# Second layer of a two-layer graph network: SyncE's plain stores, edge net's product six chunks ahead, nine component products in one VectorE operation from wider table rows

## The chip, the cores and the metric

The kernel is one program on one core of a Trainium2 chip. The metric is the device time of an execution in microseconds (us), lower is better.

## The reference

100,000 edges, sorted by their target node, join 3125 nodes of 160 features (64 scalars, 32 vectors of 3 components). Two layers add messages to the nodes; each starts with a layer norm and a ReLU. The change touches the second layer only. With h_s, h_v the projected node rows, per edge (all in float32):

```python
hid = silu(edge_scalars @ fc_w1 / 8)               # (E, 64)
w1, w2, w3, w4, w5 = split(hid @ fc_w2 / 8)        # 64, 64, 32, 32, 32 columns
es, ev = h_s[edge_src], h_v[edge_src]              # gathered rows
m_s1 = w1 * es * e0                                # e0, e1: the edge's 1 + 3 factors
m_s2 = w4 * einsum('eci,ei->ec', ev, e1) / 3       # dot product
m_v1 = (w2 * es)[:, :, None] * e1[:, None, :]
m_v2 = w3[:, :, None] * ev * e0[:, :, None]
m_v3 = w5[:, :, None] * cross(ev, e1[:, None, :]) / 2
agg  = segment_sum([m_s1, m_s2, m_v1, m_v2, m_v3], edge_dst) / 4   # 480 columns per node
```

The 480 columns of a node are then projected, gated and added to it.

## The kernel before

**Order of the work.** The first layer takes about the first 2230 us and a combining stage about 300 us more; both are untouched. The second layer's loop over the edges runs from about 2604 to 3711 us. Its edges go in 392 chunks of 256 (two groups, `G = 2`, of 128). Eight chunks (`Q1`) are a super, of which there are 49; four chunks (`Q`) are a quad. `loop_steps` writes each engine's queue: per chunk t a stage with the work of chunks at fixed distances from t. The semaphores of `LB` join the engines. Each engine works its own queue in order.

**One chunk.** GpSimd gathers the 160-column rows of `hid_tab` for both groups into one of eight slots of `gat1` (`gather1`, L739), three chunks ahead in its queue, once the products of the chunk four back are made (`LB["m"]`). TensorE makes the edge net's hidden part for a quad in one matmul (`fc`, L993) at t + 4, ScalarE applies silu (`hidden`, L1310) at t + 3, TensorE multiplies by `w_edge1` (`w1`, L1003, 224 columns for each group, two PSUM buffers `Wr`) at t + 2, and ScalarE scales the result by the four factors of the edge into `WS` (`weigh1`, L1328, eight operations a chunk) at t + 1. VectorE makes the 480 message columns `M` (two buffers) from `gat1` and `WS` in eight operations (`products1`, L1891 to L1900) and the one-hot matrix of the target places (`one_hots1`, L1865). TensorE adds the chunk into a window of 128 nodes with four weight loads and matmuls of 480 columns (`sc1`, L1018), at t - 1. A float32 matmul stands in the trace as two records.

**One super.** After its eight chunks ScalarE copies the window from PSUM to `agS` (`take_window`, L1339), and GpSimd adds it to `agg_tab` in device memory with an accumulating DMA (`add_mids`, which calls `add_rows`, L712), because two windows that follow each other share a node. SyncE loads per quad 256 KB of `e64` (`scalars1`, L599), per super the source indices (`places1`, L610) and the edge factors (`factors1`, L620). After the loop SyncE reads `agg_tab` back and the nodes are finished.

**Before the loop.** The projected nodes go from `TAB` to `hid_tab` in five DMAs of GpSimd's queue (L726), each for five tiles of 128 nodes. SyncE loads some hundred small constants at the program's start, `w_edge1` among them.

There is a second branch (`wide`), taken where a super's targets span over 128 nodes; these inputs don't take it.

## Time and profile before

| | |
|---|---|
| median of 3 runs | 3768.85 us (3767.3 to 3769.95) |
| profiled execution | 3771.15 us, span 3769.5 us |
| granted TensorE clock, mean | 0.975 |
| TensorE matmul busy | 3470.3 us (92%) |
| TensorE weight load busy | 2652.6 us (70%) |
| VectorE busy | 3409.4 us (90%) |
| ScalarE busy | 3056.4 us (81%) |
| GpSimd busy | 2526.4 us (67%) |
| DMA queue of GpSimd | 211.04 MB, 22.8% of 16 engines |
| DMA queue of SyncE | 202.83 MB, 17.0% of 16 engines |

The span is what the trace covers; the execution is 1.65 us longer. Busy time is a union of the instructions' durations. Instructions of one engine overlap in the records (a VectorE operation starts before the record of the one ahead has ended), so the price of an operation is read from start to start and not from its duration. All averages cover three stages; the rows of the loop itself stand in the section before the prediction.

### The profile page before, as it was taken

What the parts mean: (1) busy time and instruction counts of PE and PEld (TensorE: products, weight loads), DVE (VectorE), ACT (ScalarE), POOL (GpSimd) and SP (SyncE); (2) the same over time, 40 slices, a digit from 0 to 9 for tenths busy, and PEclk for the clock granted to TensorE, in tenths of its full rate; (3) what the DMA queues carried; (4) which work ended last, traced back from release to release, by engine and by line L of the source; (5) the groups of instructions that cost most, each with busy time, mean ns of one, the idle gap of its engine ahead of it and who ended that gap; (6) DMA issues with size and microseconds to landing.
All of it is one profiled execution on the core that took longest, in us unless ns stands there. A gap on an engine that the chain in (4) does not pass through costs nothing. (4 is left out here: it accounts for less than half of the span.)

```text
span 3769.5 us, 93890 instructions
## 1 busy us (share of the span) xinstructions
PE 3470.3 (92%) x21340; PEld 2652.6 (70%) x21340; DVE 3409.4 (90%) x10190; ACT 3056.4 (81%) x11217; POOL 2526.4 (67%) x2474
## 2 busy tenths in 40 slices
PE   4899999999999999999999939977999999999997
PEld 3888998889988899888998938875333333333335
DVE  5899999999999999999999978876999999999995
ACT  4789999899998999989999947756777878778774
POOL 1777777777777777777777701113777777777772
PEclk8999999999999999999999979997999999999999
DMA  4333333333333333333333349981333333333333
GB/s 111 92 95 99 95 98 98 95 98 96 98 98 95 98 97 97 98 95 99 97 97 97 96 162 278 274 232 52 96 95 96 94 95 95 97 94 96 94 94 116
DMA packets 311032, 414.62 MB, mean 110 GB/s; under 512 B 112692, under 2 KB 245684, under 8 KB 310708
## 3 DMA queue, kind: packets, MB, share of 16 engines
q0 software_dynamic: 127568, 211.04, 22.8%
q1 hardware_dynamic: 183396, 202.83, 17.0%
q8 instruction: 24, 0.39, 0.0%
q14 instruction: 44, 0.36, 0.0%
HBM read 312.70 MB, written 100.94 MB: 110 GB/s over the span
## 5 line engine op out<-in xcount | busy, mean ns | idle before, releaser
L672 POOL DMA_INDIRECT ACC<-src_tab,idx x784 | 837.3, 1068 | 312.9 <-issue 238.5
L739 POOL DMA_INDIRECT ACC<-hid_tab,idx x784 | 808.9, 1032 | 243.8 <-issue 242.9
L672 POOL DMA_INDIRECT TAB<-dst_tab,idx x784 | 779.6, 994 | 238.9 <-issue 238.9
L1145 ACT ACTIVATE MT<-TR 128x768 f32<-128x768 f32 x784 | 610.5, 861 | 3.6 <-PE TR L818 3.6
L868 PE MATMUL HP<-w_hv,MT 128*128 128x128 f32 x3136 | 520.7, 289 | 0.0
L843 PE MATMUL E<-w_mv,MT 128*128 128x128 f32 x3136 | 478.5, 275 | 0.0
L810 PE MATMUL W<-w_rbf,rbf 128*128 128x224 f32 x1568 | 394.7, 375 | 59.6 <-ACT TAB L1134 24.9
L843 PEld LDWEIGHTS E<-w_mv,MT 128*128 128x128 f32 x3136 | 438.5, 192 | 0.0
L1328 ACT ACTIVATE ACC<-TR,y 128x128 f32<-128x128 f32 (+1 forms) x1568 | 418.8, 551 | 8.5 <-PE TR L1003 8.4
L1328 ACT ACTIVATE TAB<-TR,y 128x128 f32<-128x128 f32 (+1 forms) x1568 | 414.0, 423 | 0.0
L868 PEld LDWEIGHTS HP<-w_hv,MT 128*128 128x128 f32 x3136 | 413.7, 192 | 0.0
L1018 PE MATMUL HP<-M,ohE 128*128 128x480 f32 x800 | 377.3, 595 | 20.6 <-DVE M L1900 20.0
L1018 PE MATMUL E<-M,ohE 128*128 128x480 f32 x768 | 359.0, 590 | 15.4 <-DVE M L1900 14.6
L841 PE MATMUL E<-w_ms,MT 128*128 128x168 f32 x1568 | 355.6, 308 | 3.9 <-DVE V L1592 3.1
L810 PEld LDWEIGHTS W<-w_rbf,rbf 128*128 128x128 f32 x1568 | 267.9, 191 | 116.0 <-ACT TAB L1134 52.3
L1003 PEld LDWEIGHTS TR<-w_edge,ACC 64*128 64x128 f32 x1568 | 119.7, 186 | 325.0 <-ACT TAB L1328 158.0
L818 PE MATMUL TR<-ident,SC 128*128 128x128 f32 x2352 | 322.5, 273 | 3.0 <-DVE SC L1550 3.0
L866 PEld LDWEIGHTS HP<-w_hs,MT 128*128 128x128 f32 x1568 | 236.0, 190 | 121.9 <-ACT MT L1145 119.7
L818 PE MATMUL TR<-ident,M 128*128 128x128 f32 x2352 | 321.6, 273 | 0.0
L866 PE MATMUL HP<-w_hs,MT 128*128 128x64 f32 x1568 | 301.2, 274 | 4.4 <-ACT MT L1145 4.4
L1134 ACT ACTIVATE TAB<-W,ACC 128x64 f32<-128x64 f32 x1176 | 298.5, 360 | 0.0
L1134 ACT ACTIVATE ACC<-W,ACC 128x64 f32<-128x64 f32 x1176 | 298.4, 359 | 0.0
(288 smaller groups left out, 8190.6 us busy)
## 6 DMA issues: line engine op xcount, KB each, us to landing
h_tab<-ACC SPq DMA_DIRECT2D x392, 160.0 KB, 2.1
SC<-h_tab SPq DMA_DIRECT2D x50, 640.0 KB, 4.7
TAB<-h_tab SPq DMA_DIRECT2D x48, 640.0 KB, 4.8
ACC<-in_e64T SPq DMA_DIRECT2D x98, 256.0 KB
ACC<-src_tab,idx POOLq DMA_INDIRECT x784
TAB<-dst_tab,idx POOLq DMA_INDIRECT x784
ACC<-hid_tab,idx POOLq DMA_INDIRECT x784, 3.6
agg_tab<-ACC POOLq DMA_DIRECT2D x49, 240.0 KB
```

The source lines that it names most:

```text
L672: pool.indirect_dma_start(tile[:, v.slot8, g, :], None, table.ap(), bass.IndirectOffsetOnAxis(ap=idx[:, v.sslot, c:c + 1], axis=0))\
L739: pool.indirect_dma_start(gat1[:, v.slot8, g, :], None, hid_tab.ap(), bass.IndirectOffsetOnAxis(ap=idx[:, v.sslot, c:c + 1], axis=0))\
L810: ins = nc.tensor.matmul(W1[:, 224 * g:224 * (g + 1)], rbf[:, v.sslot, v.place, g, :], w_rbf[:, :], start=True, stop=True)
L818: ins = nc.tensor.transpose(to[:, b * G + g, :], Mt[:, g, lo:lo + w], ident[:, :])
L841: nc.tensor.matmul(E1[:, 0, ES * g:ES * (g + 1)], MT[:, 0, g, :], w_ms0[:, :], start=True, stop=True)
L843: ins = nc.tensor.matmul(E1[:, 1, P * g:P * (g + 1)], MT[:, 1 + b, g, :], w_mv0[:, b, :], start=(b == 0), stop=(b == 1))
L866: nc.tensor.matmul(HP[:, S * g:S * (g + 1)], MT2[:, 0, g, :], w_hs0[:, :], start=True, stop=True)
L868: ins = nc.tensor.matmul(HP[:, P + P * g:P + P * (g + 1)], MT2[:, 1 + b, g, :], w_hv0[:, b, :], start=(b == 0), stop=(b == 1))
L1018: ins = nc.tensor.matmul(AG[v.sslot][:, 0:MW], ohE[:, v.slot, g, :], M[:, v.par, g, :], start=(v.place == 0 and g == 0), stop=(v.place == ...
L1134: ins = nc.scalar.activation(o[:, 160 + 64 * k:224 + 64 * k], w[:, 160:224], ACT.Copy, scale=y_at(v, g, 1 + k))
L1145: nc.scalar.activation(dst[:, 0:3].rearrange("p k g e -> p (k g e)"), tr[:, 0:3 * G, :].rearrange("p a e -> p (a e)"), ACT.Copy).then_inc( ...
L1328: ins = nc.scalar.activation(WS[v.slot][:, g, P * k:P * k + hi - lo], wg_[:, lo:hi], ACT.Copy, scale=y1[:, v.sslot, c:c + 1])
```

## The change

- `hid_tab` and `gat1` get rows of 224 columns: the 160 of before and, behind them, components 0 and 1 of the vectors once more. Each of the five table DMAs becomes two. A gathered row is 896 bytes instead of 640.
- `w_edge1` gets 32 more columns (a second copy of w5), so the matmul of `w1` has 256 columns, and six of the eight operations of `weigh1` take 160 columns instead of 128. Two more constants are loaded.
- In `products1` one product of 3 x 96 columns for each group makes all nine products of components; it stands in place of four (L1891 to L1894). The subtraction for the cross product (L1899) becomes two.
- GpSimd's accumulating add goes (outside `wide`). SyncE stores the window with a plain DMA (`store_mids`), at t - 13 of its queue, after a wait for the window's copy and one for the store before. The node that two windows share is carried over: in the last chunk of a super `sc1` waits for the copy of the super before and adds one more matmul, of 480 columns with one weight column (`shared1`), which puts the row of that node into row 0 of the window. VectorE copies that weight column once a super; two small operations at the start make `shared`.
- `fc` is moved from t + 4 to t + 6 in TensorE's queue, `scalars1` from t + 4 to t + 8 in SyncE's.

```diff
...
-        hid_tab = nc.dram_tensor("hid_tab", [NP, D], F32)
+        hid_tab = nc.dram_tensor("hid_tab", [NP, D + 2 * C], F32)
...
-        w_edge1 = sb("w_edge1", [P, 224])
+        w_edge1 = sb("w_edge1", [P, 256])
...
-        WS = [t[:, 1024 * i:1024 * (i + 1)].rearrange("p (g f) -> p g f", g=G) for t in (flat, tabf) for i in range(2)]
-        e64 = flat[:, 8400:9424].rearrange("p (b e) -> p b e", b=2)
-        hid = flat[:, 9424:10448].rearrange("p (b e) -> p b e", b=2)
+        WS = [t[:, 1280 * i:1280 * (i + 1)].rearrange("p (g f) -> p g f", g=G) for t in (flat, tabf) for i in range(2)]
+        e64 = flat[:, 8704:9728].rearrange("p (b e) -> p b e", b=2)
+        hid = flat[:, 9728:10752].rearrange("p (b e) -> p b e", b=2)
...
-        gat1 = flat[:, 5120:5120 + 8 * G * D].rearrange("p (b g f) -> p b g f", b=8, g=G)
+        gat1 = flat[:, 5120:5120 + 8 * G * (D + 2 * C)].rearrange("p (b g f) -> p b g f", b=8, g=G)
...
+        shared = sb("shared", [P, NS1])
+        shared1 = sb("shared1", [P, 2])
...
-        fA = sb("fA", [P, G, 3, C])
-        fX = sb("fX", [P, G, 3, 2, C])
+        f9 = sb("f9", [P, G, 3, 3 * C])
...
+                load(w_edge1[rs, 224:256], a["fc_w2"][:, 192:224])
...
+            def store_mids(v, total):
+                if v.place or v.wide or not inside(v, total):
+                    return
+                sp.wait_ge(LB["ev"], v.sup + 1)
+                sp.sem_inc(s_passed, 1)
+                if v.sup_past(1):
+                    sp.wait_ge(LB["add"], v.sup * 16)
+                    sp.sem_inc(s_passed, 1)
+                row = sp.value_load(basei[0:1, bass.ds(v.sup, 1)], min_val=0, max_val=NP)
+                sp.dma_start(agg_tab.ap()[bass.ds(row, P), :], agS[:, v.sslot, 0:MW]).then_inc(LB["add"], 16)
...
-                scalars1(t + Q, total)
+                scalars1(t + 2 * Q, total)
...
+                store_mids(t + -(Q1 + 5), total)
...
-                loop_steps(sp, Q1, sups, wide, Q1, 0, sp1)
+                loop_steps(sp, Q1, sups, wide, Q1, 6, sp1)
...
-                pool.dma_start(rows5.rearrange("(j p) f -> p j f", p=P), TAB[:, 5 * i:5 * (i + 1), :]).then_inc(s_tab1d, 16)
-            pool.wait_ge(s_tab1d, 80)
+                rows5 = rows5.rearrange("(j p) f -> p j f", p=P)
+                pool.dma_start(rows5[:, :, 0:D], TAB[:, 5 * i:5 * (i + 1), :]).then_inc(s_tab1d, 16)
+                pool.dma_start(rows5[:, :, D:D + 2 * C], TAB[:, 5 * i:5 * (i + 1), S:S + 2 * C]).then_inc(s_tab1d, 16)
+            pool.wait_ge(s_tab1d, 160)
...
-                ins = add_rows(v, total, LB, agg_tab, agS, MW, flying)
+                ins = add_rows(v, total, LB, agg_tab, agS, MW, flying) if v.wide else None
...
-                    ins = nc.tensor.matmul(Wr[v.par][:, g, 0:224],
+                    ins = nc.tensor.matmul(Wr[v.par][:, g, 0:256],
...
+                if v.place == Q1 - 1 and v.sup_past(1) and not v.wide:
+                    pe.wait_ge(LB["ev"], v.sup)
+                    nc.tensor.matmul(AG[v.sslot][0:1, 0:MW], shared1[:, v.sslot:v.sslot + 1], agS[:, 1 - v.sslot, 0:MW],
+                                     start=False, stop=False)
...
-                fc(t + 4, total)
+                fc(t + 6, total)
...
-            both(pe, lambda sups, wide: loop_steps(pe, Q1, sups, wide, 4, 1, stage1))
+            both(pe, lambda sups, wide: loop_steps(pe, Q1, sups, wide, 6, 1, stage1))
...
-                    act.wait_ge(s_tab1d, 80)
+                    act.wait_ge(s_tab1d, 160)
...
-                    wg_ = Wr[v.par][:, g, 0:224]
+                    wg_ = Wr[v.par][:, g, 0:256]
...
-                        lo, hi = (0, 96) if k == 0 else (96, 224)
+                        lo, hi = (0, 96) if k == 0 else (96, 256)
...
-                        ins = nc.scalar.activation(WS[v.slot][:, g, P * k:P * k + hi - lo], wg_[:, lo:hi], ACT.Copy,
+                        ins = nc.scalar.activation(WS[v.slot][:, g, D * k:D * k + hi - lo], wg_[:, lo:hi], ACT.Copy,
...
-            for lo, hi, f in ((0, 160, ws), (160, 192, ws * R3), (192, 224, ws * R2)):
+            for lo, hi, f in ((0, 160, ws), (160, 192, ws * R3), (192, 256, ws * R2)):
...
+            ch.step(TT(shared[:, 1:NS1], nbase[:, 0:NS1 - 1], nbase[:, 1:NS1], ALU.subtract))
+            ch.step(TS(shared[:, 1:NS1], shared[:, 1:NS1], nodecon[:, 0, 0:1], None, ALU.is_equal))
...
+                if v.place == 0 and v.sup_past(1) and not v.wide:
+                    nc.vector.tensor_copy(shared1[:, v.sslot:v.sslot + 1], shared[:, bass.ds(v.sup, 1)])
...
-                    return ax(gat1[:, v.slot8, 0, lo:lo + 1], (D, G), *dims)
+                    return ax(gat1[:, v.slot8, 0, lo:lo + 1], (D + 2 * C, G), *dims)
...
-                    return ax(WS[v.slot][:, 0, lo:lo + 1], (512, G), *dims)
+                    return ax(WS[v.slot][:, 0, lo:lo + 1], (4 * D, G), *dims)
...
-                dots = ch.count(TT(fA[:, :, :, :], feat(S, (C, 3), (1, C)), wgt(P + 64, (P, 3), (1, C)), ALU.mult))
-                TT(fX[:, :, 0:2, 0, :], feat(S, (C, 2), (1, C)), wgt(2 * P + 96, (P, 2), (1, C)), ALU.mult)
-                TT(fX[:, :, 0:2, 1, :], feat(S + C, (C, 2), (1, C)), wgt(P + 96, (P, 2), (1, C)), ALU.mult)
-                crosses = ch.count(TT(fX[:, :, 2], feat(S + 2 * C, (-2 * C, 2), (1, C)), wgt(P + 96, (2 * P, 2), (1, C)), ALU.mult))
-                ch.wait(dots)
-                nc.vector.tensor_reduce(Mt[:, :, 352:384], ax(fA[:, 0, 0, 0:1], (96, G), (1, C), (C, 3)), AX.X, ALU.add)
-                TT(mid(0, (64, 4), (1, 64)), feat(0, (0, 4), (1, 64)), wgt(0, (P, 4), (1, 64)), ALU.mult)
-                ch.wait(crosses)
-                TT(mid(384, (C, 3), (1, C)), fX[:, :, :, 0, :], fX[:, :, :, 1, :], ALU.subtract)
-                TT(mid(256, (C, 3), (1, C)), feat(S, (C, 3), (1, C)), wgt(64, (0, 3), (1, C)), ALU.mult).then_inc(LB["m"], 1)
+                def part(i, k, *dims):
+                    return ax(f9[:, 0, i, C * k:C * k + 1], (9 * C, G), *dims)
+                nine = ch.count(TT(f9[:, :, :, :], feat(S, (C, 3), (1, 3 * C)), wgt(D + S, (D, 3), (1, 3 * C)), ALU.mult))
+                TT(mid(0, (S, 4), (1, S)), feat(0, (0, 4), (1, S)), wgt(0, (D, 4), (1, S)), ALU.mult)
+                ch.wait(nine)
+                nc.vector.tensor_reduce(Mt[:, :, 352:384], part(0, 0, (1, C), (3 * C, 3)), AX.X, ALU.add)
+                TT(mid(384, (C, 2), (1, C)), part(1, 2, (3 * C, 2), (1, C)), part(0, 1, (3 * C, 2), (1, C)), ALU.subtract)
+                TT(mid(448, (1, C)), part(0, 2, (1, C)), part(2, 1, (1, C)), ALU.subtract)
+                TT(mid(256, (C, 3), (1, C)), feat(S, (C, 3), (1, C)), wgt(S, (0, 3), (1, C)), ALU.mult).then_inc(LB["m"], 1)
...
```

## Rows read from the trace of the kernel before

**Rows 1.** Busy time of each engine, instructions in brackets, in 100 us of the loop.

```profile
3000.00:3100.00 100.00, 93.81 (x305) 38.31 (x304) 95.02 (x324) 78.79 (x299) 78.44 (x76) 1.00 0.38 95
```

**Rows 2.** Weight loads in time: start, duration, engine, line, operation, idle before.

```profile
3012.57 0.19 PEld L1018 LDWEIGHTS E<-M,ohE 128*128 128x128 f32 x1 [0.21 <-issue]
3012.97 0.19 PEld L1018 LDWEIGHTS E<-M,ohE 128*128 128x128 f32 x1 [0.21 <-issue]
3013.86 0.30 PEld L1003 LDWEIGHTS TR<-w_edge,ACC 64*128 64x128 f32 x4 [0.70 <-ACT TAB L1328]
3014.44 0.30 PEld L1018 LDWEIGHTS E<-M,ohE 128*128 128x128 f32 x2 [0.28 <-DVE ohE L1865]
...
3016.25 0.30 PEld L1003 LDWEIGHTS TR<-w_edge,ACC 64*128 64x128 f32 x4 [0.70 <-issue]
...
3019.50 0.30 PEld L1003 LDWEIGHTS TR<-w_edge,ACC 64*128 64x128 f32 x4 [0.76 <-issue]
```

**Rows 3.** VectorE in time, one chunk.

```profile
3006.17 0.35 DVE L1891 TENSOR_TENSOR fA<-ACC 128x192 f32<-128x192 f32 x1
3006.43 0.29 DVE L1892 TENSOR_TENSOR fX<-ACC 128x128 f32<-128x128 f32 x1
3006.63 0.29 DVE L1893 TENSOR_TENSOR fX<-ACC 128x128 f32<-128x128 f32 x1
...
3007.32 0.69 DVE L1897 TENSOR_TENSOR M<-ACC 128x512 f32<-128x512 f32 x1
3007.92 0.36 DVE L1899 TENSOR_TENSOR M<-fX 128x192 f32<-128x192 f32 x1
...
3008.79 0.36 DVE L1891 TENSOR_TENSOR fA<-ACC 128x192 f32<-128x192 f32 x1
```

**Rows 4.** GpSimd in time, about one window's add.

```profile
3026.30 1.01 POOL L712 DMA_DIRECT2D agg_tab<-ACC  x1
3027.62 1.64 POOL L739 DMA_INDIRECT ACC<-hid_tab,idx  x1 [0.30 <-issue]
3029.56 0.99 POOL L739 DMA_INDIRECT ACC<-hid_tab,idx  x1 [0.30 <-issue]
```

**Rows 5.** The adds' line: duration min/median/max in ns, first and last start.

```profile
L712 POOL DMA_DIRECT2D agg_tab<-ACC x49: 983/1020/1031, 2646.4 to 3714.2; - x49
```

**Rows 6.** The gathers' line, in the same columns, and their landing.

```profile
L739 POOL DMA_INDIRECT ACC<-hid_tab,idx x784: 940/978/2031, 2607.8 to 3704.7; - x196
...
DMA to landing us min/median/max: 2.5/3.6/4.6
```

**Rows 7.** Waits from 2800 to 3600 us: total us, times, longest.

```profile
ACT ACC L1310 <- PE W L993: 161.1, 71, 3.6
PEld TR L1003 <- ACT TAB L1328: 129.3, 142, 1.1
...
DVE fA L1891 <- DMA ACC<-hid_tab,idx: 36.8, 58, 2.3
...
PE TR L1003 <- ACT TAB L1328: 22.7, 72, 0.3
```

**Rows 8.** SyncE's loads of `e64` in one super, in time.

```profile
3035.39 0.55 SPq L599 DMA_DIRECT2D ACC<-in_e64T  x1
...
3042.17 0.57 SPq L599 DMA_DIRECT2D ACC<-in_e64T  x1
```

**Rows 9.** The last table DMA and the first gather, in time.

```profile
2602.92 0.87 POOL L726 DMA_DIRECT2D hid_tab<-TAB  x1 [6.43 <-issue]
2607.81 1.06 POOL L739 DMA_INDIRECT ACC<-hid_tab,idx  x1 [4.02 <-issue]
```

**Rows 10.** Chain that ended last: last-but-one add, last window's copy, last add.

```profile
3698.83 3.97 DMA agg_tab<-ACC
...
3712.19 0.58 ACT ACC L1339
...
3714.18 3.98 DMA agg_tab<-ACC
```

**Rows 11.** DMA issues: count, size, median us to landing; a plain store of SyncE.

```profile
h_tab<-ACC SPq DMA_DIRECT2D x392, 160.0 KB, 2.1
```

**Rows 12.** SyncE's loads of `w_edge1` at the start, in time.

```profile
29.91 5.12 SPq L396 DMA_DIRECT2D w_edge<-in_fc_w  x8
```

## The prediction

> **What bounds the kernel now.** The change lives in the second layer's loop, so I first cut the busy view to 100 us of it [rows 1]. TensorE's matmuls are at 94%, VectorE at 95%, ScalarE and GpSimd at 79 and 78%. Four engines so close together say little; what each would need if it never waited says more. Per super of eight chunks:
>
> - The period first. 49 windows are added, the first at 2646.4 [rows 5], the last but one at 3698.83 [rows 10]: 1052.4 / 47 = 22.39 us.
> - TensorE, from weight load to weight load [rows 2]. From one chunk's L1003 to the next, with nothing between but its own work: 3013.86 to 3016.25, 2.39 us. With the quad's hidden product inside: 3016.25 to 3019.50, 3.25 us. Two of eight chunks have it: 6 x 2.39 + 2 x 3.25 = 20.8 us.
> - VectorE, from the first product of one chunk to that of the next [rows 3]: 2.62 us, eight make 21.0 us.
> - GpSimd. A gather takes 0.98 us and 0.30 to the next [rows 4, 6], 16 make 20.5 us. The add puts 1.32 us between two gathers and the gather behind it has 1.94 to the next instead of 1.28 [rows 4]: 22.5 us. That is the period. "Issue" as the releaser says that it hardly ever waits for data.
>
> So GpSimd is the longest now, and TensorE and VectorE stand idle for 1.6 and 1.4 us a super. What this idle time ends with [rows 7], per super of the 36 in that view: TensorE's weights wait for ScalarE's `WS` (129.3 us in the weight row, but only 22.7 as idle of the matmuls: 0.63 us a super); VectorE waits for a gather 36.8 us, 1.02 us a super; ScalarE waits for the hidden product 161.1 us, 4.5 us a super.
>
> **The change part by part**, per super.
>
> The add leaves GpSimd: 22.5 - 1.32 - 0.66 = 20.5 us. SyncE has room: it issues two `e64` loads and two small ones a super. Behind `store_mids`' wait for `ev` in its queue stand the next `e64` load and the next indices. The wait ends about when the super's last sum is copied, one chunk into the next super; the `e64` load behind it is used some nine chunks on, the indices some ten. I cost it at nothing. If that cover is gone, the gathers of a super start late, by up to a chunk, 2.6 us.
>
> `fc` two chunks earlier: ScalarE's 4.5 us of waiting for it goes, and with it TensorE's 0.63 us, which is its echo. TensorE's own work doesn't shrink. The one buffer `W1` is no new wait: `fc` needs the hidden part of the quad before, and `w1` of that same stage needs it too. The `e64` load was asked for one quad ahead and is now asked for two.
>
> VectorE. Start to start, a product of 192 elements takes 0.26 us, of 128 0.20, of 512 0.60 [rows 3]: about 1.06 ns an element over 0.065. Four operations go: 0.26 + 3 x 0.20 = 0.87. One of 576 comes: 0.67. L1899 (0.26) becomes 128 and 64 elements, 0.20 + 0.13. Net -0.13 us a chunk, 2.49 x 8 = 19.9, and the copy of one column about 0.1: 20.0 us. The wait for the nine products is covered by the 512-wide product set between.
>
> ScalarE: six of eight operations get 32 columns more. It is busy 78.79 us with 299 of them, 0.26 us each [rows 1]; between nothing and in proportion to the columns (0.26 x 0.25 x 6 = 0.40 us a chunk) it goes from 17.6 to at most 20.8 us. It stays the shorter one; cost on the path nothing.
>
> TensorE gets work, and this decides. (a) The carried row: one matmul of 480 columns in two records. A record of that shape has 0.40 us to the next [rows 2]: 0.81 us. Its one weight column isn't in this trace. Lower end 0.81, because 480 columns stream as before; upper end, with one weight load more in the open (the 0.1 us by which L1018's first two differ from its single ones, 0.30 against 0.19) on both sides, 1.0. I take 0.81. Its wait for `ev` is for a copy made six chunks earlier. (b) `w1` with 256 columns instead of 224: 0.58 us from L1003 to L1018 [rows 2]. Lower end: 32 columns at 0.40 / 480 = 0.83 ns, twice, as the two groups lie in different rows and start together: 0.05 us a chunk. Upper end, in proportion: 0.08. I take 0.05: 0.43 us. Sum 20.8 + 0.81 + 0.43 = 22.05 us, up to 22.5 by the upper ends.
>
> So the bound moves: GpSimd 20.5, VectorE 20.0, ScalarE at most 20.8, TensorE 22.05. What is late next is TensorE itself. Of the 1.9 us by which GpSimd falls, 1.24 are eaten by TensorE's new work. With 10% of room in all the others I leave TensorE 0.15 us of waits (it has 1.6 now): 22.2 us. The loop: (22.2 - 22.39) x 48 = -9.1 us.
>
> Outside the loop. The last window: add to landing 3.98 us and 1.4 from the copy's end to its issue [rows 10]; a plain store of SyncE lands in 2.1 [rows 11]: -1.9 us. `hid_tab` in ten DMAs: the last pair puts one DMA issue more, 0.87 plus 0.30, ahead of the first gather, which everything waits for [rows 9]: +1.2. Two constants at 5.12 / 8 = 0.64 us in SyncE's queue [rows 12]: between 0 and 1.3, since other work may hide them; +0.6. VectorE's two small operations at the start lie beside the first gathers.
>
> Sum: -9.1 - 1.9 + 1.2 + 0.6 = -9.2 us. Against its own execution: 3771.15 - 9.2 = 3761.95; that execution lay 2.3 us over the median, so the median goes from 3768.85 to 3759.6.
>
> **The rivals.**
>
> *The gathers grow late (slower).* A row has 896 bytes instead of 640. VectorE waits 1.02 us a super for gathers already [rows 7], although GpSimd is never kept waiting: a gather lands 2.5 us after its issue at best, 4.6 at worst [rows 6]. The bad ones fall together: 1.02 us of idle ahead of a product sit where `e64` comes in [rows 8], from 3035.39 and from 3042.17. If landing there grows with the bytes, 4.6 becomes 6.4, and VectorE waits 1.8 more: 20.0 + 1.0 + 1.8 = 22.8 us, over TensorE's 22.05. That is +0.4 x 48 = +17, about 3786. It decides once the two issues of a chunk's gathers and their landing exceed the three chunks between their release and their use, 3 x 2.76 = 8.3 us: 2 x 1.28 + 4.6 = 7.2 doesn't, 2.6 + 6.4 = 9.0 does. For it: two buffers of `M` let VectorE run less than a chunk ahead, so a late gather reaches TensorE. Against: the loads of `e64` no longer follow each other at once, and at TensorE's pace each chunk gives the gather 0.13 us more.
>
> [...] The price and the chance here go by the rows alone.
>
> *TensorE keeps its waits (slower).* Less the 0.63 us that `fc` frees, 0.95 us of its idle time stay on top of 22.05: 23.0 us, +29 + 0, about 3798. Against: those waits are mostly those of a loop held by GpSimd.
>
> *TensorE's additions are cheaper (faster).* If both hid in gaps between records, the floor would stay near 21.3 us with VectorE and ScalarE close behind: -1.1 x 48, about 3716. Against: the pace in the dense stretch is exactly the column count's.
>
> *It doesn't do what it says*: that the sum stays with GpSimd, in the branch that isn't taken here. Then nearly no change but TensorE's; negligible.
>
> **How the numbers follow.** Forecast (22.0 to 22.35 us a super, 3750 to 3768, predicted 3759.6): 0.57. Late gathers: 0.25 (3765 to 3788). TensorE keeps its waits: 0.12. Cheaper: 0.05. Else 0.01. The range 3748 to 3788 leaves out most of the last three, under 0.2. A measurement of this kernel can tell about 0.2% from no change, 7.5 us, so faster means under 3761.3: 0.38 of the forecast's 0.57, and the cheap case: 0.43. Slower, over 3776.4: the waits that stay, and 0.15 of the late gathers: 0.27. Same: 0.30.
>
> **What would show it.** The period of the stores of `agg_tab` near 22.2 us. TensorE: L1003 to L1003 near 2.44, one extra pair of 480-column records a super with 0.81 us, matmuls busy over 97% of the loop. VectorE: the nine products at 0.67 us start to start, idle time ended by TensorE (the buffer `M`) instead of the gather. GpSimd: idle time ended by VectorE's products. ScalarE: no wait for W of over 1 us. The prediction is wrong if VectorE's waits for gathers grow beyond 1 us a super, if the extra matmul takes over 1 us, or if TensorE shows waits of over 0.4 us a super.

## The result and the profile after

The median of six runs is 3788.95 us (3785.91 to 3797.46), against 3768.17 for the kernel before on the same chip: ratio 1.0056, 95% interval 1.0043 to 1.0069. The change costs 20.8 us; the forecast was a gain of 9.2.

The profiled execution took 3789.45 us, its span is 3787.8 us, 18.3 more than the span of before. The page's first part:

```profile
PE 3509.3 (93%) x21436; PEld 2649.6 (70%) x21436; DVE 3365.4 (89%) x9456; ACT 3133.5 (83%) x11217; POOL 2514.7 (66%) x2430
```

As intended, VectorE is busy for 44 us less and GpSimd for 12 us less. Busy time of each engine in 100 us of the loop and in 800, order as in [rows 1]:

```profile
3000.00:3100.00 100.00, 96.57 (x307) 37.89 (x306) 88.98 (x249) 84.65 (x293) 75.16 (x70) 1.00 0.40 116
...
2800.00:3600.00 800.00, 774.85 (x2450) 303.27 (x2448) 714.41 (x1995) 681.66 (x2345) 606.02 (x561) 1.00 0.40 116
```

Every engine has idle time again. I take the period from the first to the last chunk's message matmul (L1018, now L1040), 391 chunk steps, times eight: 22.40 us before (1094.8 us in all), 22.88 after (1118.3). The stores say the same, (3733.4 - 2636.9) / 48 = 22.84. In 800 us there are 35.0 supers, and TensorE's matmuls are idle for 25.15 us of them, 0.72 us a super.

What is idle waits for this (total us, times, longest, same 800 us; compare [rows 7]):

```profile
ACT ACC L1350 <- PE TR L1020: 109.4, 140, 2.5
POOL ACC L756 <- DVE M L1926: 51.1, 103, 1.0
DVE f L1920 <- DMA ACC<-hid_tab,idx: 45.9, 27, 2.7
DVE f L1920 <- PE HP L1040: 19.7, 34, 0.8
...
PE HP L1040 <- DVE M L1926: 14.8, 12, 1.5
PE E L1040 <- DVE M L1926: 10.2, 9, 1.5
```

TensorE's idle time is now 14.8 + 10.2 us in 21 pieces of up to 1.5 us, all for VectorE's products (`M`), and VectorE's is for gathers: 45.9 us in only 27 pieces, up to 2.7 us. Before it was 36.8 us [rows 7]. GpSimd itself now waits for VectorE as well. The gathers' two lines (durations min/median/max in ns; then issue to landing), beside [rows 6]:

```profile
L756 POOL DMA_INDIRECT ACC<-hid_tab,idx x784: 940/948/2192, 2602.6 to 3720.9; - x196
...
DMA to landing us min/median/max: 2.7/4.2/6.2
```

The median issue is no longer than before (948 ns, 978 before), but the mean is 1082 ns instead of 1032, and 53 of 784 issues take over 1.6 us (17 before).

The landings can't be compared this way. A landing is counted from the start of the issue, and both traces hold it for only 98 of the 784 gathers: those of one place in the super, the sixth chunk before and the third after. So the 4.6 us of [rows 6] is not the worst of that kernel. VectorE's waits tell of other places. In the kernel before, 72 of the 73 chunks that wait for a gather start over 5 us after their second gather started, at most 6.28:

```profile
3398.43 1.07 POOL L739 DMA_INDIRECT ACC<-hid_tab,idx  x1 [0.30 <-issue]
3399.81 0.95 POOL L739 DMA_INDIRECT ACC<-hid_tab,idx  x1 [0.30 <-issue]
...
3406.09 0.36 DVE L1891 TENSOR_TENSOR fA<-ACC,TAB 128x192 f32<-128x192 f32 x1 [0.81 <-DMA ACC<-hid_tab,idx]
```

Landings of 6 us were there before the change. The timelines show one late chunk (start, duration, engine, line, operation, in brackets idle time and releaser), GpSimd first, then VectorE:

```profile
2999.62 1.11 POOL L756 DMA_INDIRECT ACC<-hid_tab,idx  x1 [0.30 <-issue]
3001.59 1.63 POOL L756 DMA_INDIRECT ACC<-hid_tab,idx  x1 [0.85 <-DVE M L1926]
3003.52 2.18 POOL L756 DMA_INDIRECT ACC<-hid_tab,idx  x1 [0.30 <-DVE M L1926]
3006.01 0.95 POOL L756 DMA_INDIRECT ACC<-hid_tab,idx  x1 [0.30 <-DVE M L1926]
```

```profile
3001.05 0.74 DVE L1920 TENSOR_TENSOR f<-ACC,TAB 128x576 f32<-128x576 f32 x1
3001.72 0.68 DVE L1921 TENSOR_TENSOR M<-ACC,TAB 128x512 f32<-128x512 f32 x1
3002.32 0.36 DVE L1923 TENSOR_REDUCE M<-f 128x64 f32<-128x192 f32 x1
...
3002.93 0.35 DVE L1926 TENSOR_TENSOR M<-ACC,TAB 128x192 f32<-128x192 f32 x1
3003.20 0.41 DVE L1891 TENSOR_TENSOR ohE<-E,dstf 128x256 f32<-128x256 f32 x1
3003.54 0.74 DVE L1920 TENSOR_TENSOR f<-ACC,TAB 128x576 f32<-128x576 f32 x1
3004.20 0.68 DVE L1921 TENSOR_TENSOR M<-ACC,TAB 128x512 f32<-128x512 f32 x1
3004.80 0.36 DVE L1923 TENSOR_REDUCE M<-f 128x64 f32<-128x192 f32 x1
...
3005.69 0.42 DVE L1891 TENSOR_TENSOR ohE<-E,dstf 128x256 f32<-128x256 f32 x1
...
3011.04 0.76 DVE L1920 TENSOR_TENSOR f<-ACC 128x576 f32<-128x576 f32 x1 [1.71 <-DMA ACC<-hid_tab,idx]
```

The gather of 3003.52 starts with the nine products of 3003.54, takes 2.18 us and ends where the one-hots begin, at 3005.69. The one before starts 0.54 into that same sequence of VectorE, takes 1.63 and ends at the same point of it (3003.20). Of all gathers 38 last 2.17 to 2.19 us, and each starts within 0.02 us of a nine-product operation (one more lasts 2.11 and starts 0.06 behind one); 14 last 1.63 or 1.64 and start 0.54 behind one. The next `e64` load is issued at 3004.34, the slow gather's issue ends at 3005.70, and its chunk starts only at 3011.04, 5.3 us later, after VectorE has stood for 1.71 us. This is the pattern of nearly all of the 27 waits: 20 of them, 41.9 of the 45.9 us, are for a chunk with a gather of over 2.1 us, at the two places of eight beside whose gathers the `e64` loads are issued, and the chunk starts 4.8 to 5.5 us after its last issue ended. The other seven have late landings without such a gather and come to 3.9 us (my own count over the trace). TensorE's `M` runs dry behind it at 3013.46:

```profile
3008.96 0.70 PE L1020 MATMUL TR<-w_edge,ACC 64*128 64x256 f32 x4
3009.59 1.88 PE L1040 MATMUL E<-M,ohE 128*128 128x480 f32 x4
3011.40 0.70 PE L1020 MATMUL TR<-w_edge,ACC 64*128 64x256 f32 x4
3013.46 1.85 PE L1040 MATMUL E<-M,ohE 128*128 128x480 f32 x4 [1.36 <-DVE M L1926]
...
3019.17 0.97 PE L1037 MATMUL E<-ACC,shared 128*1 128x480 f32 x2
3020.07 1.88 PE L1040 MATMUL E<-M,ohE 128*128 128x480 f32 x4
3024.32 0.70 PE L1020 MATMUL TR<-w_edge,ACC 64*128 64x256 f32 x4
3027.61 0.70 PE L1020 MATMUL TR<-w_edge,ACC 64*128 64x256 f32 x4
```

These rows also price TensorE's own work: a chunk 2.44 us (3008.96 to 3011.40), with `fc` 3.29 (3024.32 to 3027.61), the carried row 0.90 (3019.17 to 3020.07). 6 x 2.44 + 2 x 3.29 + 0.90 = 22.12 us a super is its floor in this kernel; 22.88 is 0.76 over it. Before, the same sum gives 20.8.

The end of the chain is as forecast, the plain store takes 2.21 us where the add took 3.98 [rows 10]:

```profile
3731.97 0.58 ACT ACC L1361
3733.42 2.21 DMA agg_tab<-ACC
3736.13 5.76 DMA ACC<-agg_tab
```

### The profile page after: what moved, and what is told of

Same layout as the page of the kernel before. It is cut to its first block and busy times, and to the rows that moved or that the text cites. A ratio compares the mean times of both kernels' runs of the same rounds, so it can differ in the third digit from the quotient of the medians.

```text
span 3787.8 us, 93356 instructions
## 1 busy us (share of the span) xinstructions
PE 3509.3 (93%) x21436; PEld 2649.6 (70%) x21436; DVE 3365.4 (89%) x9456; ACT 3133.5 (83%) x11217; POOL 2514.7 (66%) x2430
## 5 line engine op out<-in xcount | busy, mean ns | idle before, releaser
L756 POOL DMA_INDIRECT ACC<-hid_tab,idx x784 | 848.3, 1082 | 275.2 <-issue 199.7
L1350 ACT ACTIVATE ACC<-TR,y 128x160 f32<-128x160 f32 (+1 forms) x1568 | 446.4, 397 | 159.8 <-PE TR L1020 159.8
L1350 ACT ACTIVATE TAB<-TR,y 128x160 f32<-128x160 f32 (+1 forms) x1568 | 449.9, 435 | 0.8 <-PE TR L1020 0.6
L1040 PE MATMUL HP<-M,ohE 128*128 128x480 f32 x800 | 378.2, 596 | 27.7 <-DVE M L1926 27.7
L1040 PE MATMUL E<-M,ohE 128*128 128x480 f32 x768 | 360.1, 592 | 14.6 <-DVE M L1926 14.6
```

What stands on the lines that cost most here:

```text
L756: pool.indirect_dma_start(gat1[:, v.slot8, g, :], None, hid_tab.ap(), bass.IndirectOffsetOnAxis(ap=idx[:, v.sslot, c:c + 1], axis=0))\
L1040: ins = nc.tensor.matmul(AG[v.sslot][:, 0:MW], ohE[:, v.slot, g, :], M[:, v.par, g, :], start=(v.place == 0 and g == 0), stop=(v.place == ...
L1350: ins = nc.scalar.activation(WS[v.slot][:, g, D * k:D * k + hi - lo], wg_[:, lo:hi], ACT.Copy, scale=y1[:, v.sslot, c:c + 1])
```

## The experiments

Three edits recur. "Stores" is SyncE's store with the carried row, "lead" is `fc` at t + 6, "wide rows" is all on the 224-column table. The table has the median in us, the ratio to before with its 95% interval, the period as above, the number of this loop's gathers with an issue of over 1.6 us (called slow), and the longest landing on record. That last column rests on samples: one place of the super in before, changed, e2, f1 and f3, two to five places in the others, none where it is blank. Only equal places can be compared.

| kernel | us | ratio | period | over 1.6 us | landing |
|---|---|---|---|---|---|
| before | 3768 | 1 | 22.40 | 17 | 4.6 |
| changed (stores, lead, wide rows) | 3788.95 | 1.0056 (1.0043 to 1.0069) | 22.88 | 53 | 6.2 |
| e1 stores and lead | 3741.38 | 0.9931 (0.9914 to 0.9947) | 21.90 | 3 | 6.4 |
| e2 wide rows and lead | 3802.32 | 1.0096 (1.0079 to 1.0112) | 22.83 | 22 | 7.4 |
| e3 wide rows and stores | 3814.25 | 1.0126 (1.0109 to 1.0143) | 23.30 | 1 | 6.0 |
| e4 changed, gathers of 640 bytes | 3793.11 | 1.0073 (1.0049 to 1.0097) | 22.93 | 62 | |
| f1 changed, gathers six ahead | 3754.10 | 0.9966 (0.9952 to 0.9980) | 22.12 | 33 | 6.2 |
| f2 changed, one-hots between | 3772.72 | 1.0012 (1.0002 to 1.0021) | 22.50 | 0 | 6.5 |
| f3 changed, `e64` spread | 3752.86 | 0.9963 (0.9949 to 0.9977) | 22.15 | 33 | 3.1 |
| f4 changed, no carried row | 3735.33 | 0.9911 (0.9895 to 0.9928) | 21.88 | 16 | |
| g1 e1, gathers ahead, `e64` spread | 3730.73 | 0.9903 (0.9886 to 0.9920) | 21.74 | 37 | 4.4 |
| g2 before, gathers six ahead | 3773.23 | 1.0010 (1.0001 to 1.0020) | 22.39 | 15 | 4.1 |
| g3 stores alone | 3772.70 | 1.0015 (1.0005 to 1.0024) | 22.58 | 2 | 6.3 |
| g4 lead alone | 3793.63 | 1.0066 (1.0049 to 1.0083) | 22.88 | 25 | 6.4 |
| i1 changed, four products | 3764.36 | 0.9986 (0.9976 to 0.9995) | 22.28 | 13 | |
| i2 before, `e64` spread | 3769.98 | 0.9999 (0.9989 to 1.0008) | 22.45 | 19 | 4.6 |
| i3 lead, `e64` spread | 3761.94 | 0.9977 (0.9967 to 0.9986) | 22.16 | 7 | 3.9 |

### Which part costs the time

**e1** takes the wide rows back:

```diff
-        hid_tab = nc.dram_tensor("hid_tab", [NP, D + 2 * C], F32)
+        hid_tab = nc.dram_tensor("hid_tab", [NP, D], F32)
-        w_edge1 = sb("w_edge1", [P, 256])
+        w_edge1 = sb("w_edge1", [P, 224])
...
-                nine = ch.count(TT(f9[:, :, :, :], ...
+                dots = ch.count(TT(fA[:, :, :, :], ...   # and the three others of before
```

> The change without its wide rows: SyncE's stores with the carried row, and the edge net's product six chunks ahead; gathers of 640 bytes, four component products and a 224-column edge matmul as before. Theory A (late gathers of wide rows cost the time): TensorE's own work is 20.8 + 0.90 (the carried row as the changed kernel shows it) = 21.7 us a super, gathers land as before, the period falls to 21.8 to 22.1 us, 15 to 30 us faster than before. Rival B (TensorE's added work costs the time, whatever the gathers do): the changed kernel has 1.34 us of it and this one 0.90, so it would lie at two thirds of the way: 10 to 16 us slower than before.

It is 47.6 us faster than the changed kernel and 27 faster than before, inside theory A's 15 to 30. Its 800 us and its wait for gathers, beside 45.9:

```profile
2800.00:3600.00 800.00, 793.95 (x2559) 317.27 (x2558) 777.39 (x2669) 665.45 (x2451) 603.80 (x585) 1.00 0.34 97
...
DVE fA L1915 <- DMA ACC<-hid_tab,idx: 7.0, 7, 1.4
```

What comes with the wide rows makes the change slow: the longer gathers, the nine products in one or the wider matmul. Of the 47.6 us, 0.38 x 49 = 19 are TensorE's own work (22.12 against 6 x 2.39 + 2 x 3.25 + 0.90 = 21.74). The rest goes with the waits for gathers. It is not that they land sooner here: 103 of e1's 392 recorded landings are over 5 us, up to 6.4. But only three issues are over 1.6 us, and so nearly all of these gathers still come in time.

**e2** lets GpSimd add again, as before, and leaves the carried row out.

```diff
-                ins = add_rows(v, total, LB, agg_tab, agS, MW, flying) if v.wide else None
+                ins = add_rows(v, total, LB, agg_tab, agS, MW, flying)
...
-                store_mids(t + -(Q1 + 5), total)
```

> The change without SyncE's stores: wide rows, nine products in one, 256-column edge matmul, product six chunks ahead; GpSimd adds the windows as before and there is no carried row. Theory A (late wide gathers): VectorE's waits for gathers grow over the 1.0 us a super of before, and GpSimd with its 22.5 us still carries the adds, so 22.6 to 23.2 us a super, 10 to 40 us slower. Rival B (TensorE's own work): 21.2 us of it, under GpSimd's 22.5, so within 5 us of before.

13 us slower than the changed kernel, so the period is as theory A had it. GpSimd is full again with the add, and VectorE waits for gathers more than in any other kernel (800 us):

```profile
DVE f L1896 <- DMA ACC<-hid_tab,idx: 77.7, 67, 2.1
```

**e3** puts `fc` back to t + 4 and `scalars1` to t + Q.

```diff
-                scalars1(t + 2 * Q, total)
+                scalars1(t + Q, total)
-                fc(t + 6, total)
+                fc(t + 4, total)
-            both(pe, lambda sups, wide: loop_steps(pe, Q1, sups, wide, 6, 1, stage1))
+            both(pe, lambda sups, wide: loop_steps(pe, Q1, sups, wide, 4, 1, stage1))
```

> The change with the product four chunks ahead and e64 one quad ahead, as before; all the rest as changed. Theory A: the late gathers stay; the e64 loads follow each other at once again, and ScalarE waits for the hidden product again: 0 to 15 us slower than the changed kernel, 20 to 35 slower than before. Rival B: TensorE's own work is the same 22.14 us as in the changed kernel, so the same time within 4 us. Rival C (moving the e64 loads apart made the gathers late): faster than the changed kernel, by up to its 0.7 us a super, 35 us.

25 us slower than the changed kernel, which no theory had, and with one slow gather only: VectorE waits 2.9 us of 800 for gathers. So theory A's late gathers are not what makes e3 slow. VectorE runs the same operations in the same order as in the changed kernel, so the order alone doesn't make an issue slow (one of 784 here, 53 there); where in it the gathers start does. Here the waits go round by `fc`: ScalarE waits for it, and VectorE for ScalarE's `WS`:

```profile
ACT ACC L1332 <- PE W L1010: 147.5, 69, 2.8
...
DVE f L1920 <- ACT TAB L1350: 61.2, 67, 1.0
```

**g3** and **g4** apply the stores alone, and the lead alone, to the kernel before, with the lines just shown.

> The kernel before with SyncE's stores and the carried row alone; the product four chunks ahead, rows of 160 columns. Theory C: GpSimd is free of the adds, TensorE has 20.8 + 0.90 = 21.7 us and 0.6 of waits for ScalarE: 22.3 us, 0 to 10 us faster than before. Rival D: the same, if the late gathers stay under the cover of TensorE's new work. It tells what the product's lead is worth beside the stores: e1 less this one.

> The kernel before with the edge net's product six chunks ahead and e64 two quads ahead, and nothing else. Theory C: GpSimd still has 22.5 us, the freed 0.6 us of TensorE's waits are worth nothing: within 4 us of before. Rival E (ScalarE's and TensorE's waits were on the path): 0.3 to 0.6 us a super, 15 to 30 us faster.

The edits don't add up, and theory C missed in both. Stores alone are 4 us slower, not 0 to 10 faster. GpSimd is free, but the waits of ScalarE for `fc` and of TensorE's weights for ScalarE stay as long as before (161.1 and 129.3 us, [rows 7]). In g3, 800 us:

```profile
ACT ACC L1330 <- PE W L1008: 170.0, 70, 3.7
PEld TR L1018 <- ACT TAB L1348: 129.9, 142, 1.1
```

The lead on top of them brings 31 us (g3 to e1, 22.58 to 21.90 us a super) and with wide rows 25 (e3 to changed): the 0.63 us of the forecast was the right size. But the lead alone costs 25 us: GpSimd is the bound there, its mean gather takes 1051 ns instead of 1032, and VectorE's waits for gathers grow from 36.8 to 56.3 us (its recorded landings, of four places, in the second line):

```profile
DVE fA L1891 <- DMA ACC<-hid_tab,idx: 56.3, 61, 1.6
...
DMA to landing us min/median/max: 2.5/3.7/6.4
```

The longest recorded landing is 6.0 us and more in every kernel with one of the edits in which `e64` isn't spread and the trace holds landings, at 640 bytes a row (e1, g3, g4) and at 896 (changed, e2, e3, f1, f2). By VectorE's waits it was 6.28 in the kernel before.

### Is it the bytes of a row?

**e4** gathers 640 bytes; the 64 columns behind them are zero instead of copies, so part of the messages is not computed from the data. All else is as in the changed kernel.

```diff
-        hid_tab = nc.dram_tensor("hid_tab", [NP, D + 2 * C], F32)
+        hid_tab = nc.dram_tensor("hid_tab", [NP, D], F32)
-                    pool.indirect_dma_start(gat1[:, v.slot8, g, :], None, hid_tab.ap(),
+                    pool.indirect_dma_start(gat1[:, v.slot8, g, 0:D], None, hid_tab.ap(),
```

> The changed kernel with gathers of 160 columns (640 bytes) from a table of 160 columns; the 64 columns behind them in each slot are zero for the whole loop, so the products of components that read them are zero. All instructions of the engines stay, only the bytes of the gathers (and five table DMAs) go. Theory A: the late gathers go, the period falls from 22.88 to TensorE's 22.14 to 22.3 us, 28 to 36 us faster than the changed kernel, 5 to 15 faster than before. Rival B (not the bytes): within 5 us of the changed kernel.

The intervals of e4 and the changed kernel overlap. Its trace holds no landing, but the waits are those of the changed kernel, 27 pieces and 43.1 us in 800 us:

```profile
DVE f L1921 <- DMA ACC<-hid_tab,idx: 43.1, 27, 2.6
```

The bytes are not the cause. So what is left of the wide rows is the wider matmul (0.38 us a super) and the shape of VectorE's products. My rival had the right place and a wrong mechanism.

### What makes the gathers late

**f1** puts them six chunks ahead in GpSimd's queue instead of three (the eight slots allow it):

```diff
-                if v.past(4):
-                    wait(LB["m"], v.num - 3)
+                if v.past(8):
+                    wait(LB["m"], v.num - 7)
-                gather1(t + 3, total)
+                gather1(t + 6, total)
```

> The changed kernel with the gathers issued up to seven chunks ahead of their use instead of up to four (six in GpSimd's queue instead of three; all eight slots are used). Nothing else moves. Theory A (single gathers that come late cost the 0.7 us a super over TensorE's own 22.14): VectorE's waits for gathers go, period 22.14 to 22.3 us, 28 to 36 us faster than the changed kernel. Rival B (the loop is held by TensorE and by the hand-over between it and ScalarE and VectorE): within 5 us of the changed kernel.

**f3** loads `e64` in two DMAs whose slowest dimension is 64 rows instead of 2, with twice the count in `fc`'s wait:

```diff
-                sp.dma_start(e64[:, v.qslot, :], bass.AP(blk.tensor, blk.offset, [[SE // 2, 2], [EP, 64], [1, SE // 2]]))\
-                    .then_inc(LB["ld"][v.qslot], 16)
+                for h in range(2):
+                    sp.dma_start(e64[64 * h:64 * h + 64, v.qslot, :],
+                                 bass.AP(blk.tensor, blk.offset + (SE // 2) * h, [[EP, 64], [1, SE // 2]]))\
+                        .then_inc(LB["ld"][v.qslot], 16)
```

> The changed kernel with each e64 load as two DMAs of 64 rows, one for each half of the partitions, so that the slowest dimension is 64 instead of 2. Theory A3 (gathers land late because the e64 load keeps a few DMA engines busy): landing falls from 4.2 us median, 6.2 longest to about 2.7 median, under 4 longest, VectorE's waits fall under 0.3 us a super, 20 to 36 us faster than the changed kernel. Rival A1 alone (only the issue of the gathers is late): landing shorter, but 2.18 us gathers stay, at most 15 us faster.

**f2** puts the one-hots between the nine products and the 512-wide product:

```diff
                 nine = ch.count(TT(f9[:, :, :, :], feat(S, (C, 3), (1, 3 * C)), wgt(D + S, (D, 3), (1, 3 * C)), ALU.mult))
+                between()      # one_hots1(t + 1), no longer behind the products
                 TT(mid(0, (S, 4), (1, S)), feat(0, (0, 4), (1, S)), wgt(0, (D, 4), (1, S)), ALU.mult)
```

> The changed kernel with VectorE's one-hot operation (one input in PSUM) set between the nine products and the 512-wide product. Same operations, same sum. [...] Rival A2 (the slow gathers come from SyncE's stores and loads that start beside them): still 30 or more gathers of 2.18 us, within 8 us of the changed kernel.

**i1** keeps the wide rows but makes the products as before, in four operations and one subtraction:

```diff
-                nine = ch.count(TT(f9[:, :, :, :], ...
+                dots = ch.count(TT(fA[:, :, :, :], ...   # fX twice, crosses, reduce, 512 product, as before
```

> The changed kernel, wide rows, 256-column matmul, stores and lead included, but with the four component products and the one 192-wide subtraction of before in place of the nine products in one and the two subtractions. VectorE has 0.13 us more work a chunk than the changed kernel. Theory A1 (the order of VectorE's operations, 1.27 us of two-input operations before the reduction, makes gathers of 2.18 us, and these make the lateness): with 0.87 us as before, under ten gathers of over 1.6 us, waits for gathers under 0.3 us a super, period 22.14 to 22.4, 20 to 35 us faster than the changed kernel although VectorE does more. Rival A4 (the slow gathers come with wide rows or the table's place, not with VectorE's operations): 30 or more slow gathers stay, no faster than the changed kernel.

f1 and f3 reach TensorE's floor: 22.12 and 22.15 us a super. f1's 800 us:

```profile
2800.00:3600.00 800.00, 800.00 (x2533) 313.49 (x2530) 737.00 (x2061) 705.80 (x2424) 610.58 (x577) 1.00 0.41 119
```

and f3's landing and its only wait for a gather in 800 us:

```profile
DMA to landing us min/median/max: 2.6/2.7/3.1
...
DVE f L1922 <- DMA ACC<-hid_tab,idx: 2.2, 1, 2.2
```

So the late gathers cost the changed kernel 35 us, and the loads of `e64` are one half of their cause: in two DMAs of 64 rows they no longer hold a gather up. The trace's records of DMA packets show how a load runs (my own working, 2620 to 3700 us): its 128 packets of 2 KB spread over 7.1 us in the changed kernel (median of 94 loads, 6.5 to 7.8), with at most four in flight and 1.8 in the mean; in f3 they take 2.0 us (1.6 to 2.9), with up to 20 in flight and 7.5 in the mean. Which engines they used no record says. The landing falls with narrow rows as well: i3 is g4 with the loads split, and at the same three places of the super the longest landing is 6.4, 4.6 and 6.2 us in g4, and 3.0, 3.8 and 3.4 in i3. In the changed kernel a waiting chunk starts up to 7.64 us after its second gather started, in f3 4.85.

The other half is on GpSimd. f2 neither adds nor removes an operation, and no gather is over 1.6 us any more:

```profile
L756 POOL DMA_INDIRECT ACC<-hid_tab,idx x784: 941/948/1463, 2606.8 to 3705.9; - x196
...
DVE f L1920 <- DMA ACC<-hid_tab,idx: 8.8, 8, 2.1
```

It is 16 us faster, where I had 15 to 35 if the run of wide products is what makes issues slow, although its landing is as late as ever (6.5). i1 gives VectorE *more* work (765.8 us busy of 800 instead of 714.4) and is 25 us faster, with 13 issues over 1.6 us (under ten expected) and none over 1.73. That both halves are needed: f3 still has 33 slow issues, but no late landing, and loses nothing by them; e1 and f2 have late landings, but three and no slow issues, and VectorE waits only 7.0 and 8.8 us for gathers. f1 has both and is early enough for both.

Which operations hold a gather up? I set each gather's start against the nine products (L1920) that run then, over all gathers of the changed kernel (my own working from the trace's starts, us):

```
start behind L1920   duration          0.95 + what is left until 0.61 or 1.21
0.10                 1.46              1.46
0.20                 1.37              1.36
0.30                 1.27              1.26
0.45                 1.12              1.11
0.55                 1.03 or 1.63      1.01 or 1.61
0.70                 0.94 or 1.47      1.46
0.85                 1.31              1.31
0.95                 1.23              1.21
1.05                 1.13              1.11
1.25 to 2.50         0.95 nearly all
0.00 (-0.02)         0.95 or 2.18      2.16
```

The next operation starts at 0.67 behind the 576-wide product and at 1.27 behind the 512-wide one; the rows fit a hold that ends 0.06 us before that, at 0.61 or 1.21. A gather that starts under one of them is held to this end and then takes its 0.95 us; one that starts a hair ahead of the first, or just before its end, can miss the gap between the two and is held to the end of the second. That is a description of the starts and durations; no view shows what GpSimd does inside an issue. With the one-hots in that place (f2) the 234 gathers that start while these run, 0.65 to 0.95 behind L1920, take 0.94 or 0.95 us, and none is held twice. Both wide products read two operands from SBUF, the one-hots one (the other, `places`, lies in PSUM), the reduction one. In e1 the 111 gathers that start under the reduction take 0.94 or 0.95 us, in f2 the 181 under it as well. The small product with two SBUF operands, L1926 here and L1924 in e1, does hold: in e1 268 gathers start 0.04 to 0.12 behind it and take 1.06 to 1.12. In the changed kernel nearly all that meet it start up to 0.04 ahead of it, 227 of them, and 224 of these take 0.94 to 0.96, the other three 1.18 or 1.19; the two that start behind it take 1.03 and 1.17. So the operands part the operations that hold from those that don't in these traces; that they are the reason is not shown.

This also changes GpSimd's sum. With a mean of 1.082 us and the gap of 0.305 it needs 16 x (1.082 + 0.305) = 22.2 us a super, as much as TensorE, and not the 20.5 of the forecast. With both engines at the period, neither can make good what a late chunk costs. (That last step is argued from the sums; no run varies it alone.)

### TensorE's carried row, and the same cures elsewhere

**f4** leaves out the carried row's matmul, so the node that two windows share gets only part of its sum.

```diff
-                    nc.tensor.matmul(AG[v.sslot][0:1, 0:MW], shared1[:, v.sslot:v.sslot + 1], agS[:, 1 - v.sslot, 0:MW],
-                                     start=False, stop=False)
```

> The changed kernel without the matmul of the carried row (a node shared by two windows keeps only the second window's part); its wait and the weight column stay. Theory B (TensorE's own work sets the time): 0.90 us less a super, 44 us faster than the changed kernel. Theory A (late gathers): VectorE and the gathers then keep the loop, TensorE has more room, so only a part comes back, 5 to 25 us faster.

53.6 us less: theory A's 5 to 25 missed by far, and B's 44 is nearer. So TensorE does set the pace in the changed kernel, with the waits on top. 0.90 x 49 = 44 us are the matmul's own time. Its floor is 21.22 us and it takes 21.88 in the profiled execution, the slowest of the four, so 0.66 us of waits stay. The issues over 1.6 us fell from 53 to 16 although nothing of GpSimd or VectorE was edited; why, the runs don't tell.

**g2**, **i2** and **i3** put f1's and f3's edits on the kernel before, and f3's on g4. **g1** puts both on e1.

> The kernel before with gathers up to seven chunks ahead instead of four, and nothing else. Theory C (as predicted: GpSimd's own 22.5 us of gathers and adds held the kernel before): it was hardly ever waiting, so no change, within 4 us of before. Rival D (late gathers held it, as in the changed kernel): VectorE's 1.0 us a super of waits go, period 22.40 to 21.4 or so, 30 to 50 us faster.

> The kernel before with each e64 load as two DMAs of 64 rows. Theory C (GpSimd's own work of gathers and adds holds the kernel before): landing falls to 2.7 us, the time stays within 4 us of before, as with the gathers ahead. Rival D (late landing holds it): VectorE's 1.0 us of waits go, 20 to 50 us faster.

> The kernel before with the edge net's product six chunks ahead (which alone made it 25 us slower) and each e64 load as two DMAs of 64 rows. Rival F (the lead alone is slow because it moves the e64 loads so that gathers land later, 6.4 us at worst instead of 4.6): the 25 us come back, within 5 us of before. Theory C (it is slow because gathers meet VectorE's operations in another phase, and GpSimd, which is the bound, takes 0.3 us a super longer for them): most of the 25 us stay.

> The kernel of e1 (SyncE's stores and the product ahead, but rows of 160 columns and four component products) with both cures of the late gathers: gathers up to seven chunks ahead, e64 loads in two DMAs of 64 rows. TensorE needs 21.7 us a super and in e1 it had 21.90, so at most 0.2 is left: 21.7 to 21.8 us, 5 to 10 us faster than e1, 32 to 37 faster than before. If it gains more, something besides TensorE held e1.

On the kernel before neither cure helps (g2 is 4.5 us slower than before on its chip, i2 takes the same time), and VectorE still waits 43.6 and 41.3 us for gathers, as GpSimd itself is full: 16 x (1.03 + 0.30) + 1.02 for the add = 22.3 us. In i3 the spread takes back the 25 us of the lead and 8 more (22.16 us; waits 28.6).

i3's time is nearer to rival F, but the trace shows theory C's mechanism at work. With the exact gap of 0.305 us, 16 x (mean gather + 0.305) + 1.02 gives the period of the kernels where GpSimd adds:

| kernel | mean gather | sum | period |
|---|---|---|---|
| before | 1.032 | 22.41 | 22.40 |
| g2 | 1.033 | 22.42 | 22.39 |
| i2 | 1.036 | 22.48 | 22.45 |
| i3 | 1.018 | 22.19 | 22.16 |
| g4 | 1.051 | 22.72 | 22.88 |
| e2 | 1.054 | 22.76 | 22.83 |

From g4 to i3 shorter issues account for 0.53 of the 0.72 us. So the split loads gave back most of the lead's loss by way of GpSimd's issues and not by the landing as such; why the issues became shorter isn't shown. g1 is the fastest, 3730.73 us, 10.7 faster than e1 (expected 5 to 10); TensorE has no gap left:

```profile
2800.00:3600.00 800.00, 800.00 (x2582) 319.57 (x2581) 783.14 (x2690) 671.22 (x2473) 620.51 (x590) 1.00 0.37 98
```

Its 21.74 us is 6 x 2.39 + 2 x 3.25 + 0.90 exactly, with 37 slow gathers that cost nothing.

## Why the prediction was wrong

**GpSimd bounds the kernel before:** right. g2 and i2 free the data side and gain nothing, and GpSimd's sum is 22.41 of 22.40 us. But my 22.5 came to the period by two errors that cancel, see below.

**VectorE 2.49 us a chunk:** right, 3001.05 to 3003.54. **`w1` 0.05 us a chunk:** right, 2.44 against 2.39.

**The carried row at 0.81 us:** mis-sized. It took 0.90, inside the 0.81 to 1.0 I had given: 0.09 x 48 = 4 us. [Rows 2] had the price: from L1018 to the next chunk's L1003 (3014.44 to 3016.25) the two groups' message matmuls, four such records, take 1.81 us, so two take 0.90. I had taken twice the 0.40 between the first two records.

**TensorE keeps 0.15 us of waits:** this is the step that failed. It kept 0.72 by the matmuls' idle time. With the row's 0.09 that accounts for the loop to 0.02 us: forecast -9.1 us, measured +23.5 (1094.8 to 1118.3), and 32.6 / 48 = 0.68 us, against 0.09 + (0.72 - 0.15) = 0.66. I argued from averages, that all other engines had 10% of room. GpSimd had hardly any: 22.2 us of its own (see GpSimd 20.5 us below). And the waits come in few pieces (27 for gathers in 800 us, up to 2.7 us) and `M` has two buffers; a chunk that is 2 us late passes to TensorE whatever room there is on average. TensorE as the engine without slack can't win it back. Two of the three signs that I had named for a wrong prediction came: VectorE's waits for gathers are 45.9 / 35 = 1.31 us a super (over 1), TensorE's 0.72 (over 0.4).

**"The gathers grow late":** the rival that came true in sign, place (beside `e64`) and nearly in size (3786 against 3788.95), by another mechanism. That the size fits is luck. I let landing grow from 4.6 to 6.4 us with the bytes; e4 gathers 640 bytes and waits as much, e1 and g4 land at 6.4 with 640 bytes, and the kernel before already had 6.28, as the 4.6 was read from one place of the super. What the changed kernel adds is single gathers of 2.18 us on GpSimd. My condition, two issues and a landing over 8.3 us, also counted the second issue twice, as the landing runs from its start. Counted rightly, from the start of the first gather to the start of its chunk, the late chunk of before above takes 3406.09 - 3398.43 = 7.66 us, and the late one of the changed kernel 3011.04 - 3001.59 = 9.45; the 20 with a gather of over 2.1 us take 8.2 to 9.6.

**GpSimd 20.5 us:** wrong by 1.7, the second failing step behind the first. Half of it isn't the change's: with e1's mean of 1.033 us, narrow rows and no adds, the sum is 21.4. I had taken the median 0.98 for the mean, 1.03, and charged the add 1.98 us from one place [rows 4]; it costs its 1.02, as no gap stands ahead of it, and the gather behind it is one of the long ones (1.41 us on average). The other 0.8 us (22.2 less 21.4) are the longer issues of the changed kernel. I took a gather's time as its own property, while it depends on what VectorE runs at that moment (0.95 to 2.19 us in the changed kernel); the maximum of 2031 ns in the row of before [rows 6] was the sign.

**"TensorE keeps its waits":** in sum this is what is seen (0.72 against my 0.95 us), but not because they were always there: f1 and f3 run at the floor.

**The lead brings 0.63 us a super:** right beside the stores (0.68 from g3 to e1), but I had not asked what it does to the gathers: alone, g4, it loses 25 us. i3 shows that the loss goes when the `e64` loads are split, for the most part by shorter issues of GpSimd.

**Stores cost SyncE nothing:** right, they are issued in 0.33 to 0.38 us, and with the stores alone (g3) VectorE waits only 3.0 us of 800 for gathers, so no indices come late.

**Outside the loop:** the last store -1.8 us (forecast -1.9). The constants +1.0, from the first gather of the first layer at 80.1, now 81.1 (forecast +0.6, up to 1.3). The longer table write didn't show: from the last gather of the first layer (2172.2, now 2167.5) to the first of the second (2607.8, now 2602.6) it is 0.5 us less, where I had +1.2. The first layer, which nothing touches, was 5.7 us shorter in this profile; its end varies by some 8 us among the kernels here, and I can't say why. From the first gather to the loop's first message matmul it took 1.5 us longer, and the tail was 1.5 shorter in all. So the loop's +23.5 us became 18.3 in the span.

**Still open:** why of the gathers that start up to 0.04 us ahead of L1926 only three of 227 are held, but of the 65 within 0.03 us of the start of L1920 38 are, and what sets where in VectorE's sequence the gathers start: e3 runs the changed kernel's products and has one slow issue, f4 has 16.

## What to carry to other kernels

When an edit makes a new engine the bound, price the others' lateness at its worst case against the buffers between (here 2.7 us against two buffers of `M`), not by their average room. An operation that is cheaper by its own sum can cost time by where it stands: two wide VectorE products in a row delayed those of GpSimd's gathers that started just ahead of or under them (up to 2.19 us instead of 0.95), and breaking them up with an independent operation, starting the gathers earlier, or spreading the transfer that they collide with each gave back 16 to 36 us. A view's landing times may cover a few of the transfers only; check them against the waits of those who use the data. Test edits singly and in pairs: the lead lost 25 us alone and won 31 beside the stores.

## What the runs showed of the hardware that was not expected

- The issue of an indirect DMA of 128 rows takes 0.95 us on GpSimd for rows of 640 and of 896 bytes alike (the shortest 940 ns in both kernels), plus what is left of a VectorE product with two SBUF operands under which it starts, up to 2.19 us for the two wide ones in a row. 38 issues of 2.17 to 2.19 us in the changed kernel, none over 1.46 in f2 with the same operations in another order.
- The `e64` load of 256 KB with a slowest dimension of 2 has at most four of its packets in flight and takes 7.1 us (changed kernel), as two loads whose slowest dimension is 64 up to 20 and 2.0 us (f3). Gathers of another queue land later beside it: the longest landing at three places of the super is 6.4, 4.6 and 6.2 us (g4), and 3.0, 3.8 and 3.4 with the two loads (i3).
- A float32 matmul with one weight column and 480 moving columns costs 0.90 us to the start of what follows, in 48 of 48 cases of the changed kernel. With 128 weight columns it is 1.81 / 2 = 0.90 as well: the narrow weights save nothing.
